# An eight-core cross-attention and FP4 feed-forward kernel: f16 halves turned by the DMA crossbar instead of TensorE, with new orders on every engine

## The edit

The high half (ACT) and the low half (POOL) of each unit of weights, of y and of h are now made in row order in SBUF, in one of two half slots, and one DMA transpose for each unit, issued by SyncE, writes them turned. TensorE's turns of weights, y and h go, and the copies out of PSUM with them. The attention values and the gate/up products share the two fill banks with the attention's turns; the down sums take the four score banks. The bf16 squares of all kinds share one slot instead of two for each of two kinds. Scales are cut in two steps, the layer norm of all of x comes first, and the order of work on every engine is new.

```diff
+    (("x", 0), 0), (("x", 1), 0), (("x", 2), 0), (("x", 3), 1), (("p", 0, 0, 0), 0), (("p", 0, 0, 1), 1),
+    (("p", 0, 1, 0), 0), (("p", 0, 1, 1), 1), (("v", 0, 0), 0), (("p", 1, 0, 0), 0), (("v", 0, 1), 1),
...
+FILL = {name: (bank, sum(b == bank for _, b in FILL_ORDER[0:f]), f) for f, (name, bank) in enumerate(FILL_ORDER)}
+
+GU_ORDER = [name[1:] for name, _ in FILL_ORDER if name[0] == "g"]
+GU = {name: i for i, name in enumerate(GU_ORDER)}
+
+SQUARE_SLOTS = 1
...
+SQUARE_ORDER = [
+    (("w", 0), 0), (("w", 1), 0), (("w", 2), 0), (("w", 3), 0), (("w", 4), 0), (("w", 5), 0), (("w", 6), 0),
...
+HALF_SLOTS = 2
+HALF_ORDER = [
...
-def squares(nc, act, u, n):
+def squares(nc, act, u, n, sq):
     act.wait_ge(u.normed, n + 1)
-    need(act, u.rounded, n - 1)
-    nc.scalar.activation(u.sq[n], u.values[n], ACT.Square, scale=ROUND_K ** 0.5).then_inc(u.squared, 1)
-
-
-def add_steps(nc, dve, u, n):
+    nc.scalar.activation(sq, u.values[n], ACT.Square, scale=ROUND_K ** 0.5).then_inc(u.squared, 1)
...
-        gu_hi = sb("gu_hi", [P, IC, KC * 2 * P], F16)
-        gu_lo = sb("gu_lo", [P, IC, KC * 2 * P], F16)
+        gu = sb("gu", [P, IC, 2, 2, D], F16)
         dnT = sb("dnT", [P, IC, D])
+        half = sb("half", [P, HALF_SLOTS, 2 * UW], F16)
...
+        wq = gu[:, IC - 2:IC].rearrange("p u m h n -> p (u m h n)").bitcast(F32).rearrange("p (c n) -> p c n", c=KC)
+        yT = xT[:, :, :].rearrange("p k t -> p (k t)").bitcast(F16).rearrange("p (h k t) -> p h k t", h=2, k=KC)
...
-        mm = [ps(f"mm{n}", [P, 512]) for n in range(2)]
+        sq_sb = sb("sq", [P, SQUARE_SLOTS, UW], BF16)
...
+        def hT(n):
+            units_ = chunk_units(n)
+            return gu[:, units_[0]:units_[-1] + 1].rearrange("p u m h n -> p (u m h n)")[:, 0:2 * h_units.values[n].shape[1]]
+
+        def hidden_turned(c, part, t):
+            n, units_ = c // 2, len(chunk_units(c // 2))
+            at = ((part * TILES + t) * units_ + c % 2) * P
+            return hT(n)[:, at:at + P]
+
+        def turned_unit(u):
+            to = gu[:, u] if u < IC else dn[:, unit_pieces(u)[0] - 2 * IC:unit_pieces(u)[-1] - 2 * IC + 1]
+            return to.rearrange("p m h (k n) -> p (m h k) n", n=P)
+
+        def half_of(kind, n):
+            return half[:, HALVES[kind, n][0], 0:2 * kinds[kind].values[n].shape[1]]
+
+        def halves_of(kind, n, part):
+
+            if kind == "w":
+                return half_of(kind, n).rearrange("p (m h n) -> p m h n", h=2, n=D)[:, :, part, :]
+            size = kinds[kind].values[n].shape[1]
+            return half_of(kind, n)[:, part * size:(part + 1) * size]
...
-        down_bank = [mm[0][:, :], mm[1][:, :], sc[:, 2, :], sc[:, 3, :]]
+        def high_half(act, kind, n):
+            act.wait_ge(kinds[kind].scaled, n + 1)
+            slot, nth = HALVES[kind, n]
+            need(act, half_turned[slot], 16 * nth)
+            nc.scalar.activation(halves_of(kind, n, 0), whole_of(kind, n), ACT.Copy).then_inc(high[kind], 1)
+
+        def low_half(eng, engine, kind, n):
+            eng.wait_ge(high[kind], n + 1)
+            engine.tensor_tensor(halves_of(kind, n, 1), whole_of(kind, n), halves_of(kind, n, 0), ALU.subtract) \
+                .then_inc(low[kind], 1)
+
+        def turn_halves(sp, kind, n, to):
+            sp.wait_ge(low[kind], n + 1)
+            slot = HALVES[kind, n][0]
+            sp.dma_start_transpose(to, half_of(kind, n)).then_inc(half_turned[slot], 16)
+
+        down_bank = [sc[:, t, :] for t in range(TILES)]
...
+            def load_unit(u):
+                if u >= IC:
+
+                    sp.wait_ge(low["w"], min(u - 5, IC - 1) + 1)
...
+            def w_turn(u):
+                if u >= IC - 3:
+                    sp.wait_ge(q_done, GROUPS)
+                    sp.wait_ge(spread_done, len(CHUNKS))
+                turn_halves(sp, "w", u, turned_unit(u))
+
+            def y_turn(e):
+                sp.wait_ge(q_done, GROUPS)
+                turn_halves(sp, "y", e, yT[:, :, :, e * P:(e + 1) * P].rearrange("p h k t -> p (h k) t"))
+
+            def h_turn(n):
+                turn_halves(sp, "h", n, hT(n).rearrange("p (a t) -> p a t", t=P))
...
+            w_turn(5)
+            y_turn(0)
+            w_turn(6)
+            load_unit(11)
+            w_turn(7)
+            load_unit(12)
+            w_turn(8)
+            load_unit(13)
+            y_turn(1)
+            w_turn(9)
...
-            def low_of_weights(p):
-                pool.wait_ge(w_hi, p + 1)
-                pool.wait_ge(turned, FILL["q", 1] + 1)
-                nc.gpsimd.tensor_tensor(weight_part(p, 1), w_turned[:, p % 2, :].rearrange("p (k n) -> p k n", k=KC),
-                                        weight_part(p, 0), ALU.subtract).then_inc(w_lo, 1)
...
+            def w_low(u):
+                low_half(pool, nc.gpsimd, "w", u)
...
             w_times_scale(0)
             w_over_scale(3)
             w_times_scale(1)
+            w_low(0)
             w_over_scale(4)
-            add_bias(3)
-            low_of_weights(0)
-            low_of_weights(1)
+            w_low(1)
             w_over_scale(5)
-            low_of_weights(2)
             w_times_scale(2)
+            w_low(2)
+            w_times_scale(3)
+            share_max(1)
+            w_low(3)
             w_over_scale(6)
+            w_over_scale(7)
+            w_over_scale(8)
+            w_over_scale(9)
             y_root(0)
-            w_times_scale(3)
-            low_of_weights(3)
-            w_over_scale(7)
+            w_times_scale(4)
...
+            h_over_scale(2)
+            h_low(0)
             h_times_scale(1)
-            low_of_weights(22)
-            low_of_weights(23)
+            w_times_scale(15)
+            w_low(14)
+            h_low(1)
...
             h_over_scale(5)
-            low_of_weights(31)
+            h_low(4)
             h_times_scale(5)
-            low_of_weights(32)
+            h_low(5)
...
-            def turn_weights(p):
-                pe.wait_ge(w_units.scaled, p // 2 + 1)
-                fill(("w", p), split(w_raw[:, piece_slot(p), :]))
...
             def gate_up(n, t):
                 width = 2 * P * len(chunk_units(n))
-                wait_copied(pe, ("y", t))
-                pe.wait_ge(w_lo, unit_pieces(chunk_units(n)[-1])[-1] + 1)
-                if n > 0:
-                    pe.wait_ge(h_done, GU[n - 1, t] + 1)
-                else:
+                wait_half_turned(pe, "y", t)
+                units_, name = chunk_units(n), ("g", n, t)
+                for u in units_:
+                    wait_half_turned(pe, "w", u)
+                next_bank(name)
+                terms = [(a, w, c) for c in range(KC) for a, w in ((0, 0), (0, 1), (1, 0))]
+                for i, (a, w, c) in enumerate(terms):
+                    last = nc.tensor.matmul(bank_of(name)[:, 0:width], yT[:, a, c, t * P:(t + 1) * P],
+                                            gu[:, units_[0]:units_[-1] + 1, :, w, c * P:(c + 1) * P],
+                                            start=(i == 0), stop=(i == len(terms) - 1))
+                last.then_inc(turned, 1)
+
+            def down(n, t):
+                if n == 0:
                     pe.wait_ge(sub_done, TILES)
-                units_ = chunk_units(n)
-                terms = [(a, w, c) for c in range(KC) for a, w in ((y_hi, gu_hi), (y_hi, gu_lo), (y_lo, gu_hi))]
-                for i, (a, w, c) in enumerate(terms):
-                    last = nc.tensor.matmul(sc[:, t, 0:width], a[:, c, t * P:(t + 1) * P],
-                                            w[:, units_[0]:units_[-1] + 1, c * 2 * P:(c + 1) * 2 * P],
-                                            start=(i == 0), stop=(i == len(terms) - 1))
-                last.then_inc(gu_done, 1)
-
-            def turn_y(e):
-                pe.wait_ge(y_units.scaled, e + 1)
-                fill(("y", e), split(x_n[:, e, :]))
-
-            def turn_hidden(c):
-                pe.wait_ge(h_units.scaled, c // 2 + 1)
-                at = (c % 2) * P
-                fill(("h", c), [hidden(c // 2, t)[:, at:at + P] for t in range(TILES)])
-
-            def down(n, t):
-                if n == 0 and t >= 2:
-                    pe.wait_ge(h_done, GU[NCH - 1, t] + 1)
-                elif n == 0:
-                    pe.wait_ge(norm_done, 2 * TILES)
+                wait_half_turned(pe, "h", n)
+                wait_half_turned(pe, "w", IC + n)
                 for c in chunk_units(n):
-                    wait_copied(pe, ("h", c))
-                    pe.wait_ge(w_lo, 2 * IC + c + 1)
                     for i, (a, w) in enumerate(((0, 0), (0, 1), (1, 0))):
-                        last = nc.tensor.matmul(down_bank[t], hT(c, a)[:, t * P:(t + 1) * P],
-                                                weight_part(2 * IC + c, w).rearrange("p k n -> p (k n)"),
+                        last = nc.tensor.matmul(down_bank[t], hidden_turned(c, a, t), dn[:, c, w, :],
```

(163 more changed lines are left out.)

930 lines of the change are left out of this document (406 added, 524 removed), and 25 rows, old and new, of tables (FILL_ORDER, HALF_ORDER, SQUARE_ORDER).

## The computation

```python
def fp4_quant_dequant(x):                       # blocks of 16 along the last dimension
    xb = x.reshape(shape[:-1] + (shape[-1] // 16, 16))
    scale = jnp.maximum(jnp.max(jnp.abs(xb), axis=-1, keepdims=True) / 6.0, 1e-12)
    xn = xb / scale
    q = _GRID[jnp.searchsorted(_MID, jnp.abs(xn))] * jnp.sign(xn) * scale   # 0, .5, 1, 1.5, 2, 3, 4, 6
    return q.reshape(shape)

def fp4_linear(x, w):
    return jnp.einsum('bsk,nk->bsn', fp4_quant_dequant(x), fp4_quant_dequant(w))

# x (2, 2048, 512), context (2, 77, 512), 16 heads, inner width 1408, all float32
x = x + attention(layernorm(x), ctx, ctx, w_q, b_q, w_k, b_k, w_v, b_v, w_o, b_o)
y = layernorm(x)
h = silu(fp4_linear(y, w_gate)) * fp4_linear(y, w_up)
out = x + fp4_linear(h, w_down)
```

## The kernel as it stood

| what | value |
|---|---|
| time, median of 3 | 279.44 us (278.86 to 284.03) |
| profiled execution, slowest core (7) | span 277.6 us (cores: 271.0 to 277.6) |
| PE busy | 217.7 us, 78% |
| DVE busy | 205.0 us, 74% |
| POOL busy | 167.2 us, 60% |
| ACT busy | 106.5 us, 38% |
| chain that ended last, by engine | DVE 36%, PE 25%, POOL 17%, issue 16% |

### Profiler output for the unedited kernel

How to read it: one execution, slowest core, us unless ns; L and a number is a source line. 1 busy time by engine, 2 the same in 40 slices (tenths; PEclk the granted TensorE clock), 3 DMA queues, 4 the chain that set the end, 5 groups by cost and what they waited for, 6 DMA issues and landing times.

```text
span 277.6 us, 2987 instructions; the slowest of 8 cores (271.0 to 277.6 us)
## 1 busy us (share of the span) xinstructions
PE 217.7 (78%) x992; PEld 132.9 (48%) x992; DVE 205.0 (74%) x285; ACT 106.5 (38%) x183; POOL 167.2 (60%) x112
## 2 busy tenths in 40 slices
PE   7499994099889971099899986999932989949995
PEld 7396883078565830064344433435401855524541
DVE  0208993719999973399889999999683899999314
ACT  1301351127665600276354543722320565623300
POOL 4111650295765830779748878978207997989310
PEclk9658999569999998568888888688875688886888
DMA  5999980000000000000200131220000000000004
GB/s 135 278 272 339 325 305 21 0 0 2 1 0 0 4 0 0 0 0 2 77 0 0 39 115 22 64 104 2 0 0 0 0 2 0 0 0 0 2 0 152
DMA packets 4822, 15.71 MB, mean 57 GB/s; under 512 B 763, under 2 KB 891, under 8 KB 4296
## 3 DMA queue, kind: packets, MB, share of 16 engines
q1 hardware_dynamic: 4288, 15.10, 17.1%
q10 hardware_dynamic: 520, 0.42, 1.0%
HBM read 14.48 MB, written 1.05 MB: 56 GB/s over the span
## 4 chain that ended last, share of the span: by engine, by line
DVE 36%; PE 25%; POOL 17%; issue 16%; DMA 3%; ACT 2%; POOLq 0%; DVEq 0%; ACTq 0%
DVE w_raw L167 7%; POOL w_raw L179 6%; PE tp L526 6%; DVE w_raw L173 5%; DVE w_amax L137 4%; PE sc L666 4%; PE mm L666 4%; POOL w_raw L155 3%; DVE w_rec L145 3%; DMA x_res<-in_x 3%; POOL gu_lo L391 2%; PE sc L541 2%; DVE w_raw L1251 2%; PE sc L598 2%; DVE w_rec L150 2%
## 5 line engine op out<-in xcount | busy, mean ns | idle before, releaser
L643 PE MATMUL sc<-gu_hi,xT 128*128 128x512 f16 (+1 forms) x192 | 66.1, 420 | 5.6 <-ACT w_turned L811 2.4
L526 PE MATMUL tp<-ident,w_raw 128*128 128x128 f32 x176 | 31.3, 321 | 41.1 <-POOL w_raw L179 25.2
L526 PEld LDWEIGHTS tp<-ident,w_raw 128*128 128x128 f32 x176 | 25.1, 165 | 50.7 <-POOL w_raw L179 27.6
L155 POOL TENSOR_TENSOR w_raw<-w_raw,w_rec 128x1024 f32<-128x1024 f32 (+1 forms) x17 | 35.2, 2068 | 15.0 <-DVE w_rec L150 15.0
L179 POOL TENSOR_TENSOR w_raw<-w_raw,w_amax 128x1024 f32<-128x1024 f32 (+1 forms) x17 | 34.3, 2019 | 14.6 <-DVE w_raw L173 14.6
L643 PE MATMUL sc<-gu_lo,xT 128*128 128x512 f16 (+1 forms) x96 | 40.4, 421 | 0.0
L391 POOL TENSOR_TENSOR gu_lo<-w_turned,gu_hi 128x512 f16<-128x512 f32 x22 | 31.6, 1444 | 12.0 <-issue 6.9
L643 PEld LDWEIGHTS sc<-gu_hi,xT 128*128 128x128 f16 x192 | 21.2, 110 | 32.4 <-issue 26.2
L811 ACT ACTIVATE w_turned<-tp 128x512 f32<-128x512 f32 x33 | 19.5, 593 | 38.7 <-PE tp L526 19.8
L167 DVE SCALAR_TENSOR_TENSOR w_raw<-w_sq,w_raw 128x1024 f32<-128x1024 bf16 (+1 forms) x17 | 28.9, 1698 | 0.0
L173 DVE SCALAR_TENSOR_TENSOR w_raw<-w_sq,w_raw 128x1024 f32<-128x1024 bf16 (+1 forms) x17 | 28.0, 1646 | 0.1
(11 more groups left out here) (111 smaller groups left out, 392.2 us busy)
## 6 DMA issues: line engine op xcount, KB each, us to landing
w_raw<-in_ffn_w SPq DMA_DIRECT2D x16, 512.0 KB, 21.0
x_res<-in_x SPq DMA_DIRECT2D x2, 512.0 KB, 12.5
dnT<-in_wkT SPq DMA_DIRECT2D x1, 1024.0 KB, 10.5
gu_lo<-in_wqT SPq DMA_DIRECT2D x1, 1024.0 KB, 15.9
dnT<-in_wvT SPq DMA_DIRECT2D x1, 1024.0 KB, 18.9
wo<-in_woT SPq DMA_DIRECT2D x1, 1024.0 KB, 23.2
out<-x_res SPq DMA_DIRECT2D x4, 256.0 KB, 2.1
bo<-in_b_o ACTq DMA_DIRECT2D x1, 256.0 KB
```

The lines of the kernel that those rows point to most:

```text
L155: nc.gpsimd.tensor_tensor(blocks(u.values[n]), blocks(u.values[n]), per_block(u.rec[n]), ALU.mult) \
L526: last = nc.tensor.transpose(bank_of(name)[0:src.shape[1], c * P:(c + 1) * P], src, ident[:, :])
L643: last = nc.tensor.matmul(sc[:, t, 0:width], a[:, c, t * P:(t + 1) * P], w[:, units_[0]:units_[-1] + 1, c * 2 * P:(c + 1) * 2 * P], start= ...
```

## On the chip

Run time went up by 4.1%.

The changed kernel takes 290.93 us (median of 4 runs, 288.26 to 291.91) against 279.49 us before in the same comparison: ratio 1.0408, 95% interval 1.0352 to 1.0463. It is slower by 4%.

A forecast was written before the change was run, and what follows sets the result against it. POOL was taken as the limit: start near 27 us, about 162 us of work, 38 us of reductions and 12 us of tail make 239 us; 18 us of waits give 257 us, range 244 to 278.

The forecast's parts named there:

- 38 us of reductions: On POOL: three partition reductions each cost about 12.7 us more, 5.79 before and 6.87 behind, 38 us in all.
- 27 us of start: At the kernel's start: POOL can begin on weights near 27 us.
- 12 us of tail: At the kernel's end: last transpose, one down chunk and the store take about 12 us.
- 18 us of waits: Waits for rounded values on one square slot, and for the scales, put at 18 us.
- TensorE's turns sit on the path: Chain through DVE, PE and POOL: without 192 turns TensorE falls to some 170 us and stops setting the pace outside products.
- The 47 us of turns: On TensorE: 192 turns removed, at 1.94 us per eight, take away about 47 us of work.
- The second reduction falls into the attention: It stopped TensorE for 12.74 us before; in the attention PE, ACT and DVE have other work, gaining about 10 us.
- Behind POOL's last product of h: At the end: turns and down products remaining there fall from about 27 us to about 12 us.
- the 22 that the prediction took: Total gain from the second reduction's overlap and the shorter end: 22 us less, also giving 257 us.
- POOL becomes the limit: POOL, near 171 us of work in all, about 162 behind its start, plus 38 us of reductions, sets the time.
- The strongest way to the other side: Transposes over 7 us apiece, one queue, two half slots: POOL and ACT wait, 290 us; slower overall had chance 0.12.

## Afterwards

### Why the prediction was wrong

The prediction said 257 us (244 to 278), on the ground that TensorE's turns sat on the path, that their removal would stop TensorE from setting the pace, and that POOL, with 162 us of work, 38 us of reductions, 27 us of start, 12 us of tail and 18 us of waits, would set the end. The changed kernel takes 290.93 us, 4% more than before.

**The main cause.** The gate/up stage comes late, and the work on h that hangs on it ends up behind the third partition reduction. The first gate/up product starts at 135.6 us instead of 102.4, 33.2 us later. The new order puts more weight work ahead of it: by then DVE has done the first rounding addition of ten whole weight units instead of five and has been busy for 89.5 us instead of 68.1, and POOL for 73.9 instead of 50.7. With all reductions left out of both kernels the product is still 28.5 us late (123.3 us against 94.8), again with ten units against five ahead of it. This is read from the traces; no run changed the number of units alone.

Not all of the 33.2 us counts. Before, the first product stood alone: TensorE then waited 12.74 us, the second product came at 125.5 us (141.3 after), and the first silu, which uses its result, at 125.6 us (140.2 after). So the stage is some 15 us late where its values begin to flow. At the third reduction it has fallen further behind: 20 of 24 silus are done before, 12 after. The h values are therefore missing where they filled the time around 160 to 200 us. Before, three of six h chunks went over their scales ahead of the third partition reduction (at 166.9, 178.8 and 182.5 us); after, POOL's program has all of them behind it, and the first goes at 210.5 us. Up to 160 us little work was lost: DVE was busy for 111.9 us before and 111.2 after, with eleven weight units rounded once in both. From there to the end of the third reduction DVE did 30.05 us instead of 44.86, and POOL 17.95 instead of 31.17. Some 17 us more of each was left behind the reduction, and that last part takes 90.9 us instead of 69.1. It starts 9.9 us earlier, which leaves the 11.9 us by which the spans differ. In DVE's time these 11.9 us are 4.9 us more of idleness between 160 us and the end of the reduction, 4.9 behind it, 0.7 ahead of 160 us, and 1.3 us more of work.

How the end follows that product is seen over variants of the changed kernel with all of its work. With the attention put first, with two square slots, with four half slots, with low halves on DVE, and in an order with the product at 148.6 us, the span behind the first gate/up product was 154.8, 152.3, 149.8, 153.1 and 152.1 us, against 153.9 in the changed kernel. The last one had the product 13.0 us later and ended 11.2 us later, but its order was new on every engine; in the others the product moved by about 1 us. Before the change the same span was 175.2 us, so it is no fixed distance. And the lateness is not the only handle: with half of every low half left out, the product came 3.9 us earlier and the kernel took 16.6 us less. No kernel was made in which the product came early, so that the loss goes with its lateness is shown by the traces and by this one shift, and not by a cure.

**"TensorE's turns sit on the path."** This step failed: they were on it, and yet worth close to nothing. With three of four blocks' turns left out of the kernel before, its time fell by 0.5% (ratio 0.9953, 0.9910 to 0.9996), while PE's busy time fell by 23.9 us. The waits ahead of the turns of weights grew from 41.1 to 51.3 us. The row that the prediction read as a place on the path (TensorE idle 41.1 us before the turns, 25.2 of it for POOL) says only that TensorE waited. Others did wait for the turns (ACT's copies 19.8 us), and TensorE's turns of all kinds are 6% of the chain that ended last in the kernel before, but what they gave up came back as waits for POOL. That run kept ACT's copies out of the banks, so what their removal is worth was not tried. The 47 us of turns were too many as well: they took the 1.94 us of eight turns at 117.9 us for all, where the turns of weights and h have 31.3 us and those of y 6.2. TensorE's busy time fell by 8.9 us, to 208.8 and not to 170; the attention's score and out products took 8.3 us more, at a lower granted clock.

**"The second reduction falls into the attention, where others have work: about 10 us gained."** The overlap came as told. While POOL stood still around it, at 78.0 to 92.0 us, PE was busy for 11.46 us and DVE for 11.68, against 3.89 and 5.01 while POOL stood around its second reduction before (99.5 to 112.5). The gain did not stay: in the 13.6 us behind it DVE worked 4.72 us (9.02 in the 12.5 us behind it before). ACT waited 9.12 us for POOL's product behind the reduction, with the copy of the attention values behind that wait, and TensorE was idle 7.04 us for this copy ahead of the first out product (98.2 us instead of 71.7). The first reduction does the same: ACT waits 15.95 us for POOL's product behind it, with two copies of queries behind that wait, and the scores start at 61.7 us instead of 38.9. In the whole time the reductions cost 20 us after and 24 us before, so at most 4 us came of the 10.

**"Behind POOL's last product of h about 27 us remain before, about 12 after."** This gain did not come either. In the chain that ended last, 27.3 us remain behind that product before and 31.0 after: a product of weights and a low half of POOL stand in between, then a transfer of 4.26 us and 16.65 us of down products. The two gains, 10 and 15 us, also add up to 25 and not to the 22 that the prediction took.

**Why the attention is late** is explained in part only. When ACT and DVE took the attention ahead of their waits for the reductions, the scores came 13.1 us earlier, the first out product 5.9 us, and the gate/up product not at all. In that variant, POOL's order still held y's root behind the second reduction (at 108.7 us), and ten weight units were still rounded ahead of the product. The granted clock is lower too. Before, TensorE was at 0.98 from 60 to 80 us and at 1.00 from 80.0 to 102.4; after, it was at 0.69 and 0.71. The first scores took 4.28 us instead of 2.24, the first out product 6.10 instead of 3.65. From 50 to 60 us both kernels were granted 0.50, the lower of the two levels (1.2 of 2.4 GHz); after, TensorE ran nothing there, and the first scores came behind 15.27 us of idleness. Shares between the levels are means over a stretch. The out products together took 18.9 us instead of 14.8, the score products 14.9 instead of 10.7. The missing turns alone do not bring the clock down so far: with three of four turns left out of the kernel before, it was 0.93 from 60 to 80 us and 0.89 from 80.0 to 104.8, and the first three out products took 3.65, 3.60 and 3.67 us. How much of the 33.2 us the clock makes was not tried by itself.

**"POOL becomes the limit, with 162 us of work behind the start."** The sum was 257 us and the span is 289.5. Work is 170.1 us instead of 162, the three reductions 43.6 instead of 38, the tail 14 instead of 12, and the waits are 34.8 us instead of 18: they make 17 of the missing 32.5 us. And POOL is no limit by itself: with the ten low halves of y and h moved to DVE its busy time fell by 18.6 us, and the kernel took 291.06 us. With half of every low half left out, POOL fell by 24.4 us and DVE by 14.9 without any work less, and the time by 16.6 us. Nor does the sum of the two busy times set the end: it was 372.2 us before, is 384.8 now, and was 365.6 with the ten low halves on DVE, at the same time as now. What the 16.6 us came from, faster DVE instructions or the shorter way of each unit through POOL, stays open. DVE gained nothing from giving the low halves of y and h away, since its rounding additions for weights and h take 84.9 us (45.4 + 39.5) instead of 76.8 and those for y 12.0 instead of 8.8, for the same elements. The same addition took 1.16 us in the changed kernel at 47.18 us, with POOL idle, and 2.96 us at 113.08 us, with POOL at work:

```profile
111.11 3.85 POOL L196 TENSOR_TENSOR w_raw<-w_raw,w_amax 128x1024 f32<-128x1024 f32 x2 [2.06 <-DVE w_amax L1151]
113.08 2.96 DVE L184 SCALAR_TENSOR_TENSOR w_raw<-sq,w_raw 128x1024 f32<-128x1024 bf16 x1
```

The addition ends at 116.04 us, 1.08 us behind the end of POOL's two products, which is about what it takes alone. The Trainium skill's page "SBUF — State Buffer", section "Terms", says that VectorE and GpSimd share a port pair that one of them holds exclusively for a full instruction while the other blocks. This trace agrees.

**The strongest way to the other side** was told as turns of over 7 us apiece. They land in 4.3 us (the median; 3.0 to 5.9), so it did not happen so, although the time that it gave, 290 us, was the one measured. With four half slots instead of two the kernel took 287.18 us, 4 us less: latency is a small part. The page "Advanced Engine Details and Errata" of the Trainium skill, section "X-Bar Transpose (TRN2)", expects 350 to 400 GB/s for such transfers; the trace has 205 to 217 GB/s in the slices that they fill between 110 and 140 us, so here the measurement is lower.

### What to carry to other kernels

Before taking work off an engine, ask of each row whether that engine makes others wait; idle time in front of its instructions does not say so. Leaving the work out in the old kernel shows in one run what its time is worth there. An in-order program turns one long wait into a wait for all that stands behind it, so put work that waits for a reduction behind the copies that the next stage needs. Where a late stage fills the gaps of an earlier one, watch when its values begin to flow and what the order puts ahead of it: here twice as many weight units stood ahead of it, and its lateness showed up only 60 us later, as idle time around a reduction, and at the end as work left over.

### What was unexpected of the hardware

- Beside POOL, a DVE addition over 128x1024 took 2.96 us instead of 1.16. POOL's low half of the same size took 2.12 us at 203.43 us and 3.10 us at 260.50 us in the changed kernel. DVE's busy time fell by 14.9 us when only POOL's work was cut.
- A partition reduction is shown as 0.37 us, but in the two kernels POOL stands idle 5.8 to 9.2 us before and about 7 us behind it. At 44.65 us in the changed kernel it was 9.15 us before, and then 7.41 behind.
- Leaving three of four turns of weights, y and h out of the kernel before was worth 0.5% of the time, and the granted clock in the attention was 0.89 to 0.93 with it, against 0.98 to 1.00 with all turns. In the changed kernel, with no such turns and longer waits of TensorE, it was 0.69 to 0.71.
